# Rest rows of an expert layer as two 64-row products, and biases as bias columns of ScalarE

**Profile.** The page is one execution under the profiler, slowest core; times in us unless marked ns, Lnnn a source line. Parts: engine busy times, 40 slices in busy tenths (PEclk is TensorE's granted clock), DMA queues, the critical chain, the costliest instruction groups (busy, mean ns, idle before and its releaser), DMA issues.

```text
span 607.0 us, 8209 instructions; the slowest of 8 cores (603.1 to 607.0 us)
## 1 busy us (share of the span) xinstructions
PE 460.4 (76%) x2688; PEld 296.2 (49%) x2688; DVE 473.8 (78%) x744; ACT 338.6 (56%) x668; POOL 271.4 (45%) x285
## 2 busy tenths in 40 slices
PE   1258145478524799998678999985889999599996
PEld 1124022134212366665445666753557766367775
DVE  5736997979998889999999699998959873654332
ACT  1058557586652777877445878763557544243441
POOL 1350963955735245546233335663252731515332
PEclk9999999999999889999778999997979999799999
DMA  5410631111200061120000421210023130026310
GB/s 140 120 41 2 196 102 52 53 52 56 86 0 0 9 117 48 52 53 28 14 1 11 108 73 53 53 39 1 0 68 100 61 82 27 0 51 139 92 54 20
DMA packets 24838, 34.24 MB, mean 56 GB/s; under 512 B 5914, under 2 KB 22234, under 8 KB 24666
## 3 DMA queue, kind: packets, MB, share of 16 engines
q1 hardware_dynamic: 23740, 33.46, 20.9%
q10 hardware_dynamic: 1056, 0.26, 0.2%
HBM read 32.42 MB, written 1.28 MB: 56 GB/s over the span
## 4 chain that ended last, share of the span: by engine, by line
PE 50%; DVE 32%; issue 6%; ACT 6%; DMA 2%; POOL 2%; ACTq 0%; DVEq 0%; SPq 0%; POOLq 0%
PE bank L611 23%; PE bank L640 13%; DVE q L1024 3%; DVE q L1190 3%; DVE ee L1171 3%; DVE rsum L1173 2%; DVE pf L1024 2%; PE bank L688 2%; PE bank L686 1%; ACT ee L815 1%; PE bank L671 1%; PE bank L555 1%; DVE th L1024 1%; DVE vt L1023 1%; DVE xq L1024 1%
## 5 line engine op out<-in xcount | busy, mean ns | idle before, releaser
L640 PE MATMUL bank<-w,uring 128*128 128x192 f32 x576 | 115.3, 340 | 0.0
L640 PEld LDWEIGHTS bank<-w,uring 128*128 128x128 f32 x576 | 102.2, 200 | 7.3 <-issue 1.9
L611 PE MATMUL bank<-tT,w1h 128*128 128x384 f16 x384 | 98.6, 340 | 1.5 <-ACT ai L829 1.5
L611 PE MATMUL bank<-tT,w1l 128*128 128x384 f16 x384 | 97.5, 337 | 0.0
L883 POOL TENSOR_TENSOR uring<-uring,lring 128x384 f32<-128x384 f32 x48 | 58.5, 1224 | 78.7 <-DVE uring L1296 48.2
L883 POOL TENSOR_TENSOR uring<-uring,wring 128x384 f32<-128x384 f32 x48 | 51.6, 1078 | 91.7 <-DVE uring L1296 89.8
L1024 DVE TENSOR_SCALAR lring<-lring 128x384 f32<-128x384 f32 x96 | 38.4, 400 | 55.5 <-ACT lring L793 55.5
L937 POOL TENSOR_SCALAR ee<-ee,rs 128x187 f32<-128x187 f32 x96 | 54.9, 590 | 58.3 <-DVE rs L1177 58.3
L793 ACT ACTIVATE lring<-bank,lift 128x384 f32<-128x384 f32 x96 | 55.8, 581 | 34.2 <-PE bank L611 33.1
L719 ACT ACTIVATE uring<-bank 128x384 f32<-128x384 f32 x96 | 47.0, 490 | 49.7 <-PE bank L611 49.6
L1296 DVE SCALAR_TENSOR_TENSOR uring<-uring,lring 128x384 f32<-128x384 f32 x96 | 68.9, 717 | 3.3
(11 more groups left out here) (191 smaller groups left out, 898.0 us busy)
## 6 DMA issues: line engine op xcount, KB each, us to landing
lring<-w_rows SPq DMA_DIRECT2D x96, 96.0 KB, 3.4
wring<-w_rows SPq DMA_DIRECT2D x96, 96.0 KB, 2.9
lring<-in_w SPq DMA_DIRECT2D x4, 768.0 KB, 5.5
uring<-in_w SPq DMA_DIRECT2D x4, 768.0 KB, 5.5
w<-in_w SPq DMA_DIRECT2D x1, 2304.0 KB, 10.9
x<-in_x SPq DMA_DIRECT2D x8, 192.0 KB
ee<-in_wqk SPq DMA_DIRECT2D x1, 960.0 KB, 7.3
out<-res SPq DMA_DIRECT2D x8, 96.0 KB
```

What stands on the lines that cost most here:

```text
L611: last = mm(ps[:, 0:COLS], w[:, col:col + 128], T[:, j, :], start=n == 0, stop=n == 4)
L640: last = mm(o, slot_cols(u[t3 % RING][:, :], s), w2[:, t3, :], start=False, stop=t3 == TILES - 1, skip_group_check=True)
```

**Old kernel.**

- time, median of 3 runs: 609.22 us
- profiled execution: 608.8 us, span of the slowest core 607.0 us
- busy of the span: PE 460.4 us (76%), DVE 473.8 (78%), ACT 338.6 (56%), POOL 271.4 (45%)
- chain that ended last: PE 50%, DVE 32%, issue 6%, ACT 6%; of it the first layer's products (L611) 23%, the second layer's (L640) 13%
- mean of one: Relu of B_L (L793) 581 ns, Gelu of B_G (L719) 490 ns
- granted clock of TensorE: 0.828 to 0.962 over the eight cores

**Computes.**

```python
t = xf * jax.lax.rsqrt(jnp.mean(xf * xf, axis=-1, keepdims=True) + EPS) * scale
g = t @ gate_w.T + gate_b                       # 192 -> 16
vals, idx = jax.lax.top_k(g, K)
w = jax.nn.softmax(vals, axis=-1) / K
h = jnp.einsum('th,ehf->tef', t, w1) + b1       # 192 -> 384 for each expert
x_glu, x_lin = jnp.split(h, 2, axis=-1)
x_glu = jnp.minimum(x_glu, LIMIT)
x_lin = jnp.clip(x_lin, -LIMIT, LIMIT)
h = x_glu * jax.nn.sigmoid(ALPHA * x_glu) * (x_lin + 1.0)
y = jnp.einsum('tei,eih->teh', h, w2) + b2
```

**Modification.** The low part of the rest rows, w1l5, now lies twice, in rows 0 to 63 and in rows 64 to 127, and so do the rest rows of t in `tT[:, 3]`. At the start of a tile two 64-row products run, one from rows 0 to 63 into B_G and one from rows 64 to 127 into B_L, and both open their sums; four products follow for each half. TensorE now waits for the Gelu and for the Relu of the tile before ahead of both. The biases leave the matmuls: b1 is a column for each tile, which ScalarE's Gelu and Relu take as their bias (the linear half's with the lift in it). The gate's bias is a product of one row. To write the rest rows twice, the second transposition job of stage C has nine transposes in place of three. The bias rows' way through memory, the memsets of w1l5 and tT, and the rows of ones are gone.

```diff
+            HALF_TERMS = ((0, w1h0), (1, w1h0), (2, w1hR), (0, w1l0))
...
+                        elif not A:
+                            nc.tensor.transpose(slot_cols(ps[:, 0:COLS], s), split[:, s, 128:256], id16[:])
+                            for r0 in (0, 64):
+                                last = nc.tensor.transpose(slot_cols(ps[r0:r0 + 64, COLS:2 * COLS], s),
+                                                           split[:, s, 128:C], id16[:])
...
-                        for n, (j, w) in enumerate([(0, w1h0), (1, w1h0), (2, w1hR), (0, w1l0), (3, w1l5)]):
-                            last = mm(B_M[:, 16 * s:16 * s + 16], slot_cols(t_[:, j, :], s), w[:, g0:g0 + EXPERTS],
-                                      start=n == 0, stop=n == 4)
+                        o = B_M[:, 16 * s:16 * s + 16]
+                        for n, (j, w) in enumerate(HALF_TERMS):
+                            mm(o, slot_cols(t_[:, j, :], s), w[:, g0:g0 + EXPERTS], start=n == 0, stop=False)
+                        mm(o, slot_cols(t_[0:64, 3, :], s), w1l5[0:64, g0:g0 + EXPERTS], start=False, stop=False)
+                        last = mm(o, gate_one[:], gate_b[:], start=False, stop=True)
...
                         def products(ps, col):
-                            for n, (j, w) in enumerate([(0, w1h0), (1, w1h0), (2, w1hR), (0, w1l0), (3, w1l5)]):
-                                last = mm(ps[:, 0:COLS], w[:, col:col + 128], T[:, j, :], start=n == 0, stop=n == 4)
+                            for n, (j, w) in enumerate(HALF_TERMS):
+                                last = mm(ps[:, 0:COLS], w[:, col:col + 128], T[:, j, :], start=False, stop=n == 3)
                             return last
 
                         pe.wait_ge(*d_u.at(d, f - 1))
+                        pe.wait_ge(*d_v.at(d, f - 1))
+                        for ps, r0, col in ((B_G, 0, c0), (B_L, 64, c0 + 384)):
+                            mm(ps[:, 0:COLS], w1l5[r0:r0 + 64, col:col + 128], T[r0:r0 + 64, 3, :], start=True, stop=False)
                         products(B_G, c0).then_inc(d_g_ps.sem, 1)
...
-                        pe.wait_ge(*d_v.at(d, f - 1))
                         products(B_L, c0 + 384).then_inc(d_l_ps.sem, 1)
...
-                        S.activation(u[f % RING][:], B_G[:, 0:COLS], ACT.Gelu_apprx_sigmoid, scale=1.0 / WSCALE
-                                     ).then_inc(d_u.sem, 1)
+                        S.activation(u[f % RING][:], B_G[:, 0:COLS], ACT.Gelu_apprx_sigmoid, scale=1.0 / WSCALE,
+                                     bias=b1[:, 0, f:f + 1]                                     ).then_inc(d_u.sem, 1)
...
-                            S.copy(tT[cp][:, 2, :].bitcast(f32), B_M[:, 0:192]).then_inc(c_tT.sem, 1)
-                            S.copy(tT[cp][0:64, 3, :].bitcast(f32), B_M[0:64, 0:192]).then_inc(c_tT.sem, 1)
+                            S.copy(tT[cp][:, 2:4, :].bitcast(f32), B_M[:, 0:384].rearrange("p (s c) -> p s c", s=2)
+                                   ).then_inc(c_tT.sem, 1)
...
-                        S.activation(lin[f % LRING][:], B_L[:, 0:COLS], ACT.Relu, bias=lift[:]).then_inc(d_v.sem, 1)
+                        S.activation(lin[f % LRING][:], B_L[:, 0:COLS], ACT.Relu, bias=b1[:, 1, f:f + 1]).then_inc(d_v.sem, 1)
...
-                        main, rest = stage[c % 2][:, 0, 0:n], stage[c % 2][0:64, 1, 0:n]
+                        main, rest = stage[c % 2][:, 0, 0:n], stage[c % 2][:, 1, 0:n]
...
-                        G.tensor_tensor(w1l5[0:64, cs], rest, w1hR[0:64, cs], ALU.subtract).then_inc(w_ready.sem, 1)
+                        G.tensor_tensor(w1l5[:, cs], rest, w1hR[:, cs], ALU.subtract).then_inc(w_ready.sem, 1)
```

More of the change, by code:

```diff
@@ L55 @@
 CHUNKS = [(TILES * 256, EXPERTS)] + [(c, CHUNK) for c in range(0, TILES * 256, CHUNK)]
-B1ROWS = -(-W1COLS // 64)
 GLU_MAX = LIMIT / (1.0 + float(np.exp(-ALPHA * LIMIT)))
@@ L120, in build @@
         magic = sb("magic", [128, 1], f32)
-        lift = sb("lift", [128, 1], f32)
+        b1 = sb("b1", [128, 2, TILES], f32)
+        gate_b = sb("gate_b", [1, EXPERTS], f32)
+        gate_one = sb("gate_one", [1, 128], f32)
         patlow = sb("patlow", [128, 1], f32)
@@ L205, in build @@
         rec = sb("rec", [96, 12], f32)
[L206 to L209, removed]
         yw = ee[:].rearrange("p u n -> p (u n)")[:, 0:1920].rearrange("p (t f) -> p t f", t=2)
@@ L225, in build @@
         rec_in = Signal("rec_in")
-        b1_out = Signal("b1_out")
-        b1_in = Signal("b1_in")
         pool_prep = Signal("pool_prep")
@@ L286, in build @@
         c_tT_ps = Signal("c_tT_ps", 2)
-        c_tT = Signal("c_tT", 3)
+        c_tT = Signal("c_tT", 2)
         c_gate_ps = Signal("c_gate_ps")
@@ L363, in build @@
         PREP_REC, PREP_DONE = 5, 37
-        POOL_VT, POOL_B1, POOL_DONE = 2, 6, 14
+        POOL_VT, POOL_B1, POOL_DONE = 1, 3, 11
         def chunk_jobs(k, t):
@@ L384, in misc_jobs @@
             if runs(k - 1):
-                Cs = {10: [("pr0", c_proj, 0), ("pr1", c_proj, 1)], 12: [("tT0", c_tT, 0), ("tT1", c_tT, 2)],
+                Cs = {10: [("pr0", c_proj, 0), ("pr1", c_proj, 1)], 12: [("tT0", c_tT, 0), ("tT1", c_tT, 1)],
                       13: [("gate", c_gate, 0)], 15: [("wT", c_wT, 1)]}
@@ L452, in _ @@
                           (pr, a["recip"][960:1152].unsqueeze(0).to_broadcast([128, C]))])
-            load(ld_rows, [(lnscale[:], a["lnscale"]), (b1s[:], a["b1"]), (linrow[:], a["linrow"]),
+            load(ld_rows, [(lnscale[:], a["lnscale"]), (b1[:], a["b1"]), (gate_b[:], a["gate_b"]),
                            (vrow[:, 0, :], a["sw_row"][:, 768:960].to_broadcast([128, C])),
@@ L461, in _ @@
             load_chunk(1)
[L462 to L467, removed]
             def spread_weights(b):
@@ L572, in misc @@
                 elif name == "gate":
-                    pe.wait_ge(*c_tT.at(b, 2))
+                    pe.wait_ge(*c_tT.at(b, 1))
                     t_ = tT[bpar]
@@ L577, in misc @@
                         pe.wait_ge(w_ready.sem, 1)
-                        pe.wait_ge(b1_in.sem, 32)
+                        pe.wait_ge(ld_rows.sem, 16 * 9)
                     for s in range(3):
-                        for n, (j, w) in enumerate([(0, w1h0), (1, w1h0), (2, w1hR), (0, w1l0), (3, w1l5)]):
-                            last = mm(B_M[:, 16 * s:16 * s + 16], slot_cols(t_[:, j, :], s), w[:, g0:g0 + EXPERTS],
-                                      start=n == 0, stop=n == 4)
+                        o = B_M[:, 16 * s:16 * s + 16]
[3 more added lines that the diff above has]
+                        last = mm(o, gate_one[:], gate_b[:], start=False, stop=True)
                     last.then_inc(c_gate_ps.sem, 1)
@@ L597, in body @@
                         if f == 0:
-                            pe.wait_ge(*c_tT.at(d, 2))
+                            pe.wait_ge(*c_tT.at(d, 1))
                             if d == 0:
@@ L896, in expert_weights @@
                 for tl in (vt[0][:].rearrange("p a h e -> p (a h e)").bitcast(f32),
-                           vt[1][:].rearrange("p a h e -> p (a h e)").bitcast(f32), w1l5[:].bitcast(f32)):
+                           vt[1][:].rearrange("p a h e -> p (a h e)").bitcast(f32)):
                     last = G.memset(tl, 0.0)
@@ L901, in expert_weights @@
                 step(G.tensor_scalar(lsw[:], lnscale[:], WSCALE, 1.0, ALU.mult, ALU.mult))
-                step(G.tensor_scalar(b1s[:], b1s[:], linrow[:], WSCALE, ALU.add, ALU.mult))
-                step(G.tensor_copy(b1h[:], b1s[:]))
-                step(G.tensor_tensor(b1l[:], b1s[:], b1h[:], ALU.subtract))
+                step(G.tensor_scalar(b1[:, 1, :], b1[:, 1, :], WSCALE, LIMIT * WSCALE, ALU.mult, ALU.add))
                 assert n_prep[0] == POOL_B1, n_prep[0]
@@ L954, in body @@
                         pool.wait_ge(w_high.sem, c + 1)
-                        main, rest = stage[c % 2][:, 0, 0:n], stage[c % 2][0:64, 1, 0:n]
+                        main, rest = stage[c % 2][:, 0, 0:n], stage[c % 2][:, 1, 0:n]
                         G.tensor_scalar(main, main, lsw[:, 0:1], 1.0, ALU.mult, ALU.mult)
-                        G.tensor_scalar(rest, rest, lsw[0:64, 1:2], 1.0, ALU.mult, ALU.mult).then_inc(w_scaled.sem, 1)
+                        G.tensor_scalar(rest, rest, lsw[:, 1:2], 1.0, ALU.mult, ALU.mult).then_inc(w_scaled.sem, 1)
                         pool.wait_ge(w_scaled.sem, c + 1)
                         G.tensor_tensor(w1l0[:, cs], main, w1h0[:, cs], ALU.subtract)
-                        G.tensor_tensor(w1l5[0:64, cs], rest, w1hR[0:64, cs], ALU.subtract).then_inc(w_ready.sem, 1)
+                        G.tensor_tensor(w1l5[:, cs], rest, w1hR[:, cs], ALU.subtract).then_inc(w_ready.sem, 1)
                     if t == 10 and runs(k - 1):
@@ L979, in body @@
                         G.tensor_tensor(res[(par + 1) % 2][:], h2[:], cn[:], ALU.add).then_inc(c_res.sem, 1)
-            for tl in (tT[0][:, 3, :].bitcast(f32), tT[1][:, 3, :].bitcast(f32)):
```

(18 more changed lines are left out.)

**After the run.** Run time went up by 1.6%.

The time went from 609.16 us to 618.57 us (medians of 8 runs each, 608.33 to 610.1 and 616.84 to 622.72): ratio 1.0158, 95% interval 1.0135 to 1.0182. The profiled execution took 622.34 us, one of the two longest, with spans from 606.6 us (core 3) to 620.5 us (core 7), where they were 603.1 to 607.0 before.

What follows compares the result with a forecast made beforehand. In the feed-forward steps TensorE was taken to set the pace at the end and to share it with VectorE before. Sum: 609.2 - 3 - 6 + 2 - 1 = 601; predicted 601.2 us, range 594.5 to 608.

Steps and rivals of the forecast that it cites:

- Two half products in opposite halves run at the same time: Feed-forward tiles: two 64-row products overlap, as two opposite-half transposes lay in 0.22 us where one takes 0.214.
- a tile costs nine slots, 0.16 us less: Feed-forward tiles: nine product slots instead of ten, saving 0.16 us a tile, 15.6 us of TensorE over 96 tiles.
- The 3 us expected from the last block: Last block, about 24 tiles bound by TensorE: 3 us saved, 3.5 us at most.
- the 6 expected from the blocks before it: The 72 tiles before the last block: half of 11.7 us of TensorE time, 6 us, shortens the kernel.
- The new wait for the Relu: Between tiles: the wait for B_L fits with 0.16 us to spare, part of which the weight loads need.
- Six more transposes a block: Each block: about 0.13 us or somewhat more each, up to 1 us a block, partly paired, 2 us back in all.
- Half of TensorE's time counts, since VectorE is as full: The 72 tiles before the last block: of 11.7 us saved on TensorE, half, 6 us, shortens the time.
- The preparation gives 1 us: Start of the kernel: dropping the bias round trip through memory and the memsets gives perhaps 1 us.
- The slower side: Whole kernel: slower, about 614 us, if half products run one after the other and the transposes stay; chance 0.09.
- Serial half products and an exposed Relu: Tiles: nothing saved, Relu wait exposes 0.1 us a tile, 10 us at worst, half likely hidden; about 614 us, slower 0.09.

**Why the prediction was wrong.**

The kernel was forecast to get 8 us faster, to 601.2 us with a range of 594.5 to 608, and got 9.4 us slower. The main cause is stage C, the projection and gate of each block, and not the expert tiles at which the change aims. With the gate and the second transposition put back as before, and the new pair kept in all 96 tiles, the kernel took 608.21 us against 618.57.

- **Two half products in opposite halves run at the same time: right.** Two of them lie in 0.34 us, where one has a median of 0.33.
- **So a tile costs nine slots, 0.16 us less: wrong, the step that failed in the tiles.** It was read from the distance between two 64-row transposes alone, not from what stands ahead of the first and behind the second. A load for a 64-row product behind 128-row products, and the load of the 128-row product that follows, were not covered by running products: 0.10 us ahead of the pair and 0.11 behind it, against the 0.16 saved. The step from tile to tile in the last block rose from 2.60 to 2.65 us, and went back to 2.60 with the same two products over all 128 rows. The Trainium skill, "TensorEngine Tiling (Array Packing)", Key Properties, says that a change of the tiling mode drains the engine; the trace agrees, by those 0.21 us for each pair. The 3 us expected from the last block (3.5 at most in the prediction, where 24 times 0.163 are 3.9) came as a loss of 1.2, and the 6 expected from the blocks before it did not come: with stage C as before, half-height and full-height products gave 608.21 and 608.33 us.
- **The new wait for the Relu fits with 0.16 us to spare: right.** With the wait in place and full products the step was 2.60 us.
- **Six more transposes a block cost 2 us in all: the place was right, the term too small.** They added 1.1 us to each block at TensorE (0.29 to 1.40 us, at 1.2 GHz); the half-width transposes ran as pairs, but each switch between full and half width cost as well. With the transposition put back alone the time fell by 3.8 us, to 614.81.
- **The gate was left out of the sum, and it is the largest term.** Fifteen products of 16 columns in 0.38 us became eighteen in 1.86 us (2.6 at half clock). The three one-row float32 products of the gate's bias take 0.32 us each, and the three 64-row products among 128-row ones add 0.5 us in all. With the gate put back alone the kernel took 611.89 us, 6.7 less; without the one-row products alone 615.33, 3.2 less.
- **Half of TensorE's time counts, since VectorE is as full: this does not hold in a place where one engine waits for another.** The transpositions begin when VectorE's split is done, after 14.4 to 14.5 us of waiting in the first block and 4.5 to 6.6 us in the others, and the tiles behind them wait for the transposition and the gate. 2.6 us in each of four blocks is 10.4 us, what the two put back gave. That the two agree so well is in part luck: in the second block the way from the 13th to the 25th Gelu took 3.6 us more on cores 1, 3 and 5 than with stage C put back (70.6 against 67.0), and the next 12 tiles gave 2.5 of it back (50.3 against 52.8), while on other cores a low clock added to it.
- **The clock was not in the sum.** After the wait for VectorE the clock is at 1.2 GHz (0.52 granted in the stretch from 301 to 308 us on core 2 before the change). Before the change it was back at 308 us on that core; with the change it stayed low until 322 on core 4, while core 3 had most of it back at 308. These two cores began level (199.4 and 199.6 us) and ended 5.1 us apart; the slowest of eight sets the time. In this place four of the eight cores ran the gate at half clock, and from the 13th to the 25th Gelu they took 74.1 to 74.3 us, the others 70.6 to 71.8; before the change all eight took 66.9 to 67.9. The Trainium skill, "TensorE: Matmul & The Clock Gate", What's actually happening, has the low level as the default that activity releases; the trace agrees so far as the clock is low after TensorE's long waits (0.52) and comes back in dense stretches (0.99 in the next). No run holds the clock fixed, so its share of the loss stays open.
- **The preparation gives 1 us: it gave more at the start of the kernel, and nothing clear of noise in its time.** With stage C put back, the first Gelu came at 198.9 us on average over the cores with the pair and at 199.4 with full-height products, 201.1 before the change. In the changed kernel the longer transposition and gate of the first block, which stand ahead of that Gelu, took it up again (201.2 us). These are averages of one profile each, in which the cores spread over 3 to 6 us. With stage C and full-height products put back the time was 608.33 us, ratio 0.9994 with an interval from 0.9978 to 1.0010: the mean span of a core was 2.1 us shorter than before, the slowest one's, which sets the time, by no more than the interval.
- **The slower side was named with another mechanism.** Serial half products and an exposed Relu were to give 614 us; neither happened.

The trace before the change already had both prices, on core 1 at the full clock. L543 and L544 are transposes of full width one behind another, L686 and L692 such transposes with one of half width (L688) between them, and L611 is the product behind the pair of 64-row transposes that starts at 269.44:

```profile
268.81 0.23 PE L686 MATMUL bank<-id,pat 128*128 128x128 f16 x1
268.97 0.24 PE L688 MATMUL bank<-id,pat 128*64 128x128 f16 x1
269.14 0.23 PE L692 MATMUL bank<-id,pat 128*128 128x128 f16 x1
...
269.59 0.50 PE L611 MATMUL bank<-tT,w1h 128*128 128x384 f16 x2
...
282.96 0.22 PE L543 MATMUL bank<-id,split 128*128 128x128 f16 x1
283.02 0.22 PE L544 MATMUL bank<-id,split 128*128 128x128 f16 x1
```

A transpose costs 0.06 us among its like and 0.16 to 0.17 next to one of another width, and behind the 64-row pair, whose transposes are only 64 columns long, 0.15 us pass before the next product starts.

**What to carry to other kernels.**

Price a small product by its form, not by its columns: where products are short, one of another height or width among them costs a load that no neighbour covers, and a bias as a one-row float32 product can cost more than all the others together (0.96 us of the gate's 1.86; whether its one row or its type does it was not separated). A pair of half-array products saves one slot, 0.16 us here, and pays two switches, 0.21 us; that several pairs in a row would gain is an estimate from these numbers, and was not run. And ask of every extra instruction in which stage it falls: 2.6 us a block behind a long wait made the kernel 10.4 us longer, while the pair in the dense stage, at which the change aimed, made a difference of 0.1 us.

**What the runs showed of the hardware.**

- A switch from 128-row to 64-row products and back cost 0.10 and 0.11 us in the tiles, with products of 384 columns at 2.4 GHz; a single 64-row product of 16 columns among 128-row ones cost about 0.17 us more than a full one (0.90 less 0.38 us, three times).
- A one-row float32 product with 16 columns held TensorE for 0.32 us at 2.4 GHz and 0.54 at 1.2; the five 16-column products of 128 rows in float16 take 0.13 us together (0.38 us for fifteen).
- A 128-column transpose took 0.06 us from start to start among others of full width, and 0.16 to 0.17 where full and half width alternate (2.4 GHz).
- A Gelu of 384 columns took 579 ns with a column as its bias and 490 ns without. The Trainium skill, "ScalarE: Activation LUTs", What ACT_TABLE_LOAD costs, gives about 93 ns for each such operand; the trace has 89 for it.
- The same program had most of its full clock back at 308 us on one core (core 3) and at 322 us on another (core 4), and between the 11th and the 25th tile, which hold this place, the first took 79.6 us and the second 83.4 (from Gelu to Gelu).
